# Seven of 196 row gathers issued one row at a time by the sync engine

### What is the reference?

```python
gate = jax.nn.silu(edge_attr @ W1.T + b1) @ W2.T + b2
gate = gate + jnp.sum(emb[atom_z[src]] * (emb[atom_z[dst]] @ adaptW.T), axis=-1, keepdims=True)
cw = jnp.where(distances < CUTOFF, 0.5 * (jnp.cos(jnp.pi * distances / CUTOFF) + 1.0), 0.0)
mj = node_mult[dst]
msg = gate * h[dst] * (cw * mj)[:, None]
agg = jax.ops.segment_sum(msg, src, num_segments=N)
tot = jax.ops.segment_sum(mj, src, num_segments=N)
x = h + agg / jnp.clip(tot, 1e-08, None)[:, None]
x = (x - mean(x)) / jnp.sqrt(var(x) + LN_EPS) * gamma + beta
# and a last layer norm over h + x
```

### What does the change do?

In chunks 12, 18, ..., 48 the fourth gather is left out on GpSimd. The sync engine brings the 128 row numbers of that gather to one partition, loads them into its registers eight at a time and issues one 200-byte DMA per row, from a byte address that it computes from the register; 24 rows at each of its steps, spread over six steps, from ten steps before the chunk. VectorE waits for both kinds of transfer before it uses the chunk. The ring of gathered tiles has 11 in place of 12.

```diff
--- before.py
+++ after.py
@@ -8,6 +8,7 @@
 BF16 = mybir.dt.bfloat16
 F32 = mybir.dt.float32
 I32 = mybir.dt.int32
+U8 = mybir.dt.uint8
 AX_X = mybir.AxisListType.X
 
 P = 128
@@ -30,11 +31,17 @@
 NT = NCH * C
 RING = 4
 PEEL = RING + 1
-TG = 12
+TG = 11
 AHEAD = 12
 TAIL = 4
 ARING = 3
 PACE = 3
+HT = C - 1
+HSTEP = 6
+HROWS = 24
+HFROM = 2
+HCH = tuple(range(AHEAD, NCH, HSTEP))
+HG = 8
 BLOCKS = C * (C + 1) // 2
 
 W = H + 2
@@ -85,7 +92,7 @@
 LAST = 6
 
 
-def gnn_resnorm(nc, x, table, src_row, dst_col, src_col, weight, attr, z_rows, z_before, w1, b1, w2, emb_t, adapt_t,
+def gnn_resnorm(nc, x, table, src_row, dst_row, dst_col, src_col, weight, attr, z_rows, z_before, w1, b1, w2, emb_t, adapt_t,
                 gamma, beta, out):
     sums = nc.dram_tensor("sums", (SUM_ROWS, S), F32, kind="Internal").ap()
     ctx = ExitStack()
@@ -156,6 +163,8 @@
         tg = [carve3(C, W) for _ in range(TG)]
         idx = [carve(C, I32) for _ in range(RING)]
         zb = carve(C, BF16)
+        carve(-at[0] % 4)
+        hrow = carve(P, I32, parts=1)
         msg = carve3(C, H)
         rhs = carve3(C, S)
         agg = [carve3(C, S) for _ in range(ARING)]
@@ -249,6 +258,8 @@
         s_gp = sem("s_gp")
         s_mask = sem("s_mask")
         s_moved = sem("s_moved")
+        s_hrow = sem("s_hrow")
+        s_htg = [sem(f"s_htg{n}") for n in range(2)]
         s_idx = sem("s_idx")
         s_m1 = sem("s_m1")
         s_m2 = sem("s_m2")
@@ -327,6 +338,30 @@
             for n in range(2, CLEARS):
                 sp.dma_start(sums_p[:, n * CLEAR_J * S:(n + 1) * CLEAR_J * S], clear).then_inc(s_zero, 16)
 
+            octets = table.rearrange("n w -> (n w)").rearrange("(a n) -> a n", a=1).bitcast(U8)
+
+            def hand(m, lo):
+
+                c = HCH[m]
+                if lo == 0:
+                    sp.wait_ge(s_hrow, 16 * (m + 1))
+                    if m >= 2:
+                        sp.wait_ge(s_zb, HCH[m - 2] + 1)
+                    sp.wait_ge(s_msg, c - (TG - 1))
+                hi = min(lo + HROWS, P)
+                for g in range(lo, hi, HG):
+                    n = min(HG, hi - g)
+                    _, rows = nc.values_load_multi_w_load_instructions(hrow[0:1, g:g + n], engines=(sp.engine,), min_val=0, max_val=N - 1,
+                                                                       skip_runtime_bounds_check_because="node numbers")
+                    for i in range(n):
+                        sp.dma_start(tg[c % TG][g + i:g + i + 1, HT, :].bitcast(U8), octets[:, bass.ds(rows[i] * (4 * W), 4 * W)]).then_inc(s_htg[m % 2], 16)
+
+            def hand_row(m):
+
+                c = HCH[m]
+                sp.dma_start(hrow[:, :], dst_row[c * C + HT:c * C + HT + 1, :]).then_inc(s_hrow, 16)
+
+            hand_row(0)
             for k in range(NCH - PEEL):
                 if k >= PACE:
                     sp.wait_ge(s_pool, k - PACE + 1)
@@ -337,6 +372,11 @@
                     sp.wait_ge(s_set, SET_TOTAL)
                 lo = k * CJ
                 sp.dma_start(xc[:, lo:lo + CJ, :], x_v[:, lo:lo + CJ, :]).then_inc(s_xp[k % RING], 16)
+                m, part = (k - HFROM) // HSTEP, (k - HFROM) % HSTEP
+                if k >= HFROM and m < len(HCH):
+                    hand(m, part * HROWS)
+                    if part == HSTEP - 1 and m + 1 < len(HCH):
+                        hand_row(m + 1)
             load(NCH - 1)
 
             sp.wait_ge(s_xpad, 1)
@@ -432,6 +472,8 @@
                     pool.wait_ge(s_col, 16)
                 if t == 0 and c >= TG:
                     pool.wait_ge(s_msg, c - (TG - 1))
+                if c in HCH and t == HT:
+                    return
                 pool.indirect_dma_start(tg[r][:, t, :], None, table, bass.IndirectOffsetOnAxis(
                     ap=cols[:, g:g + 1], axis=0)).then_inc(s_tg[r], 16)
 
@@ -671,7 +713,10 @@
 
             def partner(c, f):
 
-                dve.wait_ge(s_tg[f % TG], (c // TG + 1) * 64)
+                dve.wait_ge(s_tg[c % TG], sum(16 * (C - (k in HCH)) for k in range(c % TG, c + 1, TG)))
+                if c in HCH:
+                    m = HCH.index(c)
+                    dve.wait_ge(s_htg[m % 2], 16 * P * (m // 2 + 1))
                 if f >= 1:
                     dve.wait_ge(s_bc, c)
                 V.tensor_copy(zb, tg[f % TG][:, :, H + 1].bitcast(I32)).then_inc(s_zb, 1)
@@ -998,6 +1043,7 @@
         "in_x": x,
         "in_table": table,
         "in_src_row": src_p.reshape(NCH, EC),
+        "in_dst_row": dst_p.reshape(NT, P),
         "in_cols": dst_p.reshape(NT, P).T,
         "in_src_col": src_p.reshape(NT, P).T,
         "in_weight": padded(edge_weight, 0).reshape(NT, P).T,
```

### What does the profiler show before the change?

The page is one execution under the profiler, slowest core; times in us unless marked ns, Lnnn a source line. Parts: engine busy times, 40 slices in busy tenths (PEclk is TensorE's granted clock), DMA queues, the critical chain, the costliest instruction groups (busy, mean ns, idle before and its releaser), DMA issues. The chain is left out here.

```text
span 884.3 us, 13554 instructions
## 1 busy us (share of the span) xinstructions
PE 642.6 (73%) x3490; PEld 502.4 (57%) x3490; DVE 609.5 (69%) x2087; ACT 485.2 (55%) x1407; POOL 730.1 (83%) x551
## 2 busy tenths in 40 slices
PE   0657777767786756667765785778409999999996
PEld 0557677656776755657755684767305544454453
DVE  5565866666677666666744563656348999999995
ACT  0546544444455444444533352434117999999997
POOL 7778888888888888888888878877669999999993
PEclk9987866686667677686665655556759999999999
DMA  7996444444444444444443444342253555555532
GB/s 246 419 403 175 94 85 87 84 81 62 80 85 85 86 86 82 62 78 85 86 85 51 86 71 64 51 69 15 9 158 116 190 182 180 176 187 171 177 114 113
DMA packets 76096, 106.47 MB, mean 120 GB/s; under 512 B 36978, under 2 KB 55938, under 8 KB 74242
## 3 DMA queue, kind: packets, MB, share of 16 engines
q1 hardware_dynamic: 40416, 94.75, 32.0%
q0 software_dynamic: 34496, 9.96, 15.4%
q10 hardware_dynamic: 1122, 1.04, 0.4%
HBM read 61.92 MB, written 43.79 MB: 120 GB/s over the span
## 5 line engine op out<-in xcount | busy, mean ns | idle before, releaser
L449 POOL DMA_INDIRECT sums<-arena x196 | 312.5, 1594 | 68.3 <-issue 58.2
L435 POOL DMA_INDIRECT arena<-in_table,arena x196 | 197.7, 1008 | 59.6 <-issue 50.5
L901 PE MATMUL ps<-arena 128*128 128x196 bf16 x784 | 130.9, 357 | 100.1 <-ACT arena L507 99.9
L914 PEld LDWEIGHTS ps<-arena 128*128 128x128 f32 x980 | 170.3, 264 | 12.2 <-DVE arena L755 3.5
L901 PEld LDWEIGHTS ps<-arena 128*128 128x128 bf16 x784 | 108.6, 143 | 114.5 <-ACT arena L507 106.6
L914 PE MATMUL ps<-arena 128*128 128x49 f32 x980 | 163.7, 340 | 3.4 <-DVE arena L755 3.4
L507 ACT ACTIVATE arena<-arena 128x512 bf16<-128x512 int32 x196 | 129.7, 711 | 26.3 <-DMA arena<-in_attr 14.6
L572 ACT ACTIVATE arena<-ps,rs 128x48 f32<-128x48 f32 x627 | 126.1, 376 | 1.6 <-DVE arena L835 1.6
L514 ACT ACTIVATE arena<-ps,arena 128x512 bf16<-128x512 f32 x49 | 33.6, 686 | 153.6 <-PE ps L859 153.6
L701 DVE SCALAR_TENSOR_TENSOR arena<-arena 128x128 f32<-128x128 int32 x196 | 99.8, 546 | 0.0
L684 DVE SCALAR_TENSOR_TENSOR ps<-arena,ps 128x196 f32<-128x196 f32 x196 | 74.6, 422 | 33.6 <-PE ps L901 33.5
(11 more groups left out here) (107 smaller groups left out, 1088.7 us busy)
## 6 DMA issues: line engine op xcount, KB each, us to landing
sums<-xc SPq DMA_DIRECT2D x14, 1372.0 KB, 24.0
out<-arena SPq DMA_DIRECT2D x45, 408.0 KB, 2.4
xc<-in_x SPq DMA_DIRECT2D x44, 408.0 KB, 4.5
arena<-in_src_row SPq DMA_DIRECT2D x49, 256.0 KB, 3.3
arena<-sums SPq DMA_DIRECT2D x45, 220.5 KB, 2.7
arena<-sums SPq DMA_DIRECT2D x45, 196.0 KB, 2.5
arena<-in_attr SPq DMA_DIRECT2D x49, 80.0 KB, 4.0
arena<-in_table,arena POOLq DMA_INDIRECT x196, 4.0
```

The lines of the kernel that those rows point to most:

```text
L435: pool.indirect_dma_start(tg[r][:, t, :], None, table, bass.IndirectOffsetOnAxis(ap=cols[:, g:g + 1], axis=0)).then_inc(s_tg[r], 16)
L449: pool.indirect_dma_start(sums, bass.IndirectOffsetOnAxis(ap=idx[r][:, t:t + 1], axis=0), agg[q][:, t, :], None, compute_op=ALU.add).then_ ...
L901: last = mm(p_look[g][:, b * ZW:(b + 1) * ZW], above[f % 2][:, k, t * P:(t + 1) * P], zdiff[:, k, :], start=(k == 0), stop=(k == ZK - 1))
L914: last = mm(p_agg[:, k * S:(k + 1) * S], mk[:, o:o + P], rhs[:, t, :], start=(t == k), stop=(t == C - 1))
```

### How long did it take before?

| what | us |
|---|---|
| median of three runs | 885.48 (885.43 to 886.19) |
| the profiled execution, its own time | 886.16 |
| its span in the profile | 884.3 |
| GpSimd busy | 730.1 (83%) |
| 196 gathers, busy, mean of one | 197.7, 1.008 |
| 196 scatters, busy, mean of one | 312.5, 1.594 |
| VectorE busy | 609.5 (69%) |
| TensorE matmul busy | 642.6 (73%) |

### Did it help?

Run time stayed within half a per cent, up by 0.39%.

The changed kernel took 888.82 us (median of 20 runs, 885.02 to 898.17) against 885.84 us before (20 runs, 883.37 to 887.62): a ratio of 1.0039 with a 95% interval of 1.0023 to 1.0056. It is 3 us slower, where 877.5 us was forecast, and its runs spread over 13 us where those of before spread over 4; without one run of 898.17 us they spread over 6.6.

The account below looks back on a forecast made before the run. GpSimd was taken to set the pace of the edge stage: 885.5 us less 9.1 for seven gathers gives 876.4, plus about 1 us for small pauses, forecast 877.5 us, range 875 to 905 us.

Parts of the forecast that it names:

- Seven gathers off GpSimd: Edge stage on GpSimd: seven gathers fewer at about 1.3 us each save 9.1 us, all on the path.
- the 1 us allowed: Edge stage: about 1 us added for small pauses, through the ring of 11 and where only two gathers hide scatter landings.
- What six steps of the sync engine cost: Sync engine: rows 46 to 58 us, usual issues 8, register loads 5 to 12; 59 to 78 us against 69.
- the 5 to 12 allowed: Sync engine, edge stage: register loads of row numbers perhaps cost 5 to 12 us in six steps.
- A lag of 7 us in each six steps can be absorbed: Edge stage: loads issued four chunks ahead and VectorE's lead absorb a sync-engine lag of some 7 us per six steps.
- The way to a slower kernel: Sync engine: rows at 0.5 us or more, six steps over 80 us, kernel 905 us or later; slower by over 0.2%: 0.38.

### Why was the prediction wrong?

The forecast was 877.5 us, faster; the kernel took 888.8, slower by 0.4%.

The main cause: a step of the sync engine with 24 row DMAs lasts 13.5 us, longer than GpSimd's chunk of 11.8 on the average, so that engine never waits any more and drifts against GpSimd. Its bursts (three loads, 744 KB) then fall, in some chunks, on the moment when the last scatter of the chunk lands, that is, when its completion is signalled, and the landing comes late. The lag by itself, made with register loads in place of the row DMAs and with the seven gathers left out, took the kernel from 879.65 to 889.13 us (from 0.9921 to 1.0045 of before; the changed kernel 1.0039). All 896 row DMAs without the lag, at fixed addresses, took 878.28 us (0.9930). And the bursts moved to that moment in nearly every chunk, with no row DMA of the seven gathers and no lag, made 901.92 us.

On GpSimd this costs in two ways. It pauses, since it may not start the next chunk's scatters before the landing. And some of its transfers take longer, those that begin while VectorE subtracts the mean from a piece of `x`, a 1.0 us instruction: they end 0.81 us (gathers) or 1.48 us (scatters) after it. The second is the larger part. Against the kernel with the seven gathers left out, the profile of the changed kernel is 7.8 us longer: 6.4 us are longer transfers and 1.4 us pauses. (In chunks 3 to 36 pauses rose from 0.2 to 5.9 us, but the other kernel had more of them at both ends of the stage.) The transfers held by that instruction, and what GpSimd spent, from the profiles (us; held: over 1.1 us for a gather, 1.75 for a scatter; excess: above 0.995 and 1.58):

```
kernel                                     held   excess   all transfers   pauses ahead
                                                           busy            of scatters
before                                       8      3.7       510.2            68.3
seven gathers left out                       9      4.2       502.4            72.7
all 896 row DMAs, no lag                    10      4.1       501.1            70.1
changed kernel                              18      9.1       508.8            74.1
lag alone, gathers left out                 20     10.5       510.4            74.1
bursts at the landing, gathers left out     32     16.0       512.2            83.9
```

So 4.9 of the 6.4 us (9.1 against 4.2) are in transfers beside that one instruction.

Point by point:

- **Seven gathers off GpSimd, 9.1 us, all of it on the path.** Right in kind. With the gathers left out and nothing in their place the kernel took 879.65 us, 6.9 us below before, with an interval of 4.7 to 9.3. Pauses ahead of scatters took 4.4 us back in the profile, more than the 1 us allowed.
- **What six steps of the sync engine cost, 59 to 78 us.** They took 74.3, inside the range. A row took 0.40 us with its arithmetic (228 ns for the DMA, 33 and 29 for the two register instructions, and gaps), a load of eight registers 0.78, so 16 loads some 12.5 us, just above the 5 to 12 allowed. The engine was overloaded by some 4 us in each six steps, within the 7 that the forecast had allowed.
- **A lag of 7 us in each six steps can be absorbed, because loads are issued four chunks ahead.** This is the step that failed. It asked whether data would come too late for GpSimd, and put at nothing what the transfers and VectorE's work would meet once the sync engine was no longer held in step. Data was late for ScalarE alone (14 waits for edge attributes, 65 us in all), and no pause of GpSimd ended with it. In the kernel before, the wait of the sync engine did a second job: in chunks 3 to 34 it set its bursts 9.7 to 11 us ahead of the end of a chunk's last scatter, and the landing took 1.6 us in the median, hidden behind three gathers of 3.9 us. Free of that wait, bursts 0.3 to 3 us ahead of the end made landings of 2.4 to 5.4 us.
- **The way to a slower kernel: the sync engine becomes the bottleneck, six steps over 80 us and 905 us or more.** Right about the engine, wrong about the threshold and the size. It need not starve GpSimd: 74 us in six steps against 70 are enough to lose step, and that costs 9 to 10 us. The changed kernel's runs spread over 13 us against 4, or 6.6 without one of them; a drift whose meetings differ from run to run would do that, but no run shows it.

That a burst delays a scatter's landing is shown. How it does so inside the DMA engines is not. The Trainium skill, "DMA: Bandwidth & Descriptors", section "Issuing engines are not separate DMA queues", says that transfers issued by sync, scalar and GpSimd engines run on the same 16 DMA engines and interleave; section "Queues, rings and completion order" says that a semaphore's increment lands only after every earlier write of that DMA engine, across its queues. The landings of 3.7 us behind a burst against 1.7 without one agree with both, and no run here separates the two.

The longer transfers are tied to VectorE's subtraction by the fixed distances and the counts above; no run moved that instruction by itself, and why it holds GpSimd is open. Open too is how many of them come from late landings, which release VectorE, and how many from VectorE being moved by the late edge attributes. A pause does not lengthen a scatter by itself: where VectorE's subtraction ran beside it, the first scatter after a pause took 1.96 to 2.06 us, and in chunks 37 and 41 of the changed kernel, where it did not, 1.61 us.

### What carries over to other kernels?

Before work is put on an engine that is mostly waiting, ask what its waits keep apart: a queue that is held by semaphores issues its bursts at a fixed place in each turn, and when its steps become longer than the turn of the engine that sets the pace, even by a few per cent, they land anywhere. Size the added work so that the step still ends in a wait. Here 16 rows in a step with five gathers handed over took 882.56 us, 0.9954 of before, and beat 24 rows with seven. Look at the slack of each completion (here 1.7 us of landing behind 3.9 us of gathers), since that is what a shifted burst eats. And look at which engines one landing releases together: their next instructions will run side by side.

### What did the runs show of the hardware?

- A 200-byte DMA from the sync engine takes 0.23 us of its queue (0.25 at a fixed address), 0.40 us with the arithmetic for an address from a register. 896 of them at fixed addresses, spread over the edge stage and kept in step, cost nothing that can be measured: 0.9930 of before, against 0.9921 with neither them nor the gathers.
- Bursts of 744 KB issued most often 0.3 us ahead of the end of an indirect scatter, and never more than 3 us but once, moved its landing from 1.7 to 3.7 us after that end in the median (28 chunks, against the kernel with the bursts 7 to 11 us ahead).
- An indirect DMA of GpSimd that begins while VectorE runs a 128 x 816 f32 `scalar_tensor_tensor` ends 0.81 to 0.89 us (gather, usually 1.0 us long) or 1.42 to 1.48 us (scatter, 1.6 us) after that instruction: gathers of up to 1.75 us and scatters of up to 2.16 us in the changed kernel.
- A register load took 0.78 us where all eight values were used, 0.52 us in the kernels where only one of them was, so it is no clock to build a delay on.
- A semaphore increment that stands behind three indirect scatters in GpSimd's program was seen by the sync engine 0.9 us before the first of them began in the profile, and 4.7 us before the third.
- A wait on GpSimd put down to ScalarE (its copy of a later chunk's sums) was a wait for a DMA that had released both; the second engine's own line, "<-DMA sums<-arena" at the same moment, gives it away.
